# A graph network on one core: TensorE's work behind the neighbour sums moved into both branches of a choice

### What is the reference?

```python
# 1250 nodes of 512 features, 21250 edges (src, dst)
neigh = segment_sum(x[src], dst)                 # the neighbour sums
rst = (1 + eps) * x + neigh
h = maximum(rst @ W1 + b1, 0) @ W2 + b2          # 512 -> 1024 -> 512
x = layernorm(x + h + x)
cond = silu(emb(noise) @ f_w1 + f_b1) @ f_w2 + f_b2
for i in range(4):                               # four attention blocks over the same graph
    y = cond_layer_norm(x, cond, ...)
    x = x + sparse_attention(y, src, dst, ...)   # 4 heads
    y = cond_layer_norm(x, cond, ...)
    x = x + relu(y @ m_w1[i] + m_b1[i]) @ m_w2[i] + m_b2[i]
x = layernorm(x + x_before_the_blocks)
```

### Which lines change?

The code that followed the choice becomes the body of a function, `behind_sums`, and is called at the end of each of the two branches. Its text is the same but for the indentation.

```diff
+            def behind_sums():
+
+                PARTS = ((1, 0), (0, 1), (0, 0))
...
+                for kind, a, b in l0.jobs:
+                    if kind in STEPS or kind in ("XT", "NB"):
+                        continue
+                    bank = bank_of(l0, (kind, a, b), zero_now)
...
+                products(qkv0, zero_now, 0)
+                for i in range(L - 1):
+                    c = now(i)
+                    attention(c)
+                    products(wo_m1, c, 2 * i + 1)
+                    products(m2_qkv, c, 2 * i + 2)
+                attention(last)
+                products(wo_m1, last, 2 * L - 1)
+                products(m2_last, last, 2 * L)
+
             with pe.If(most_quads <= EXACT // (HOT * ET)):
                 neighbour_sums((lambda R, k: x_high[0:R, k, :], lambda R, k: x_low[0:R, k, :]), lambda part: part.bitcast(F32R))
+                behind_sums()
             with pe.Else():
                 neighbour_sums((lambda R, k: x_high[0:R, k, :].bitcast(F32), lambda R, k: x_low[0:R, k, :].bitcast(F32)),
                                lambda part: part)
-
-
-            PARTS = ((1, 0), (0, 1), (0, 0))
...
-            for kind, a, b in l0.jobs:
...
-            products(qkv0, zero_now, 0)
...
-            products(m2_last, last, 2 * L)
+                behind_sums()
```

More of the change, by code:

```diff
@@ L1526, in neighbour_sums, with three_passes, scores, weigh @@
                         mine.then_inc(made, 1)
+            def behind_sums():
+                PARTS = ((1, 0), (0, 1), (0, 0))
+                def three_passes(to, left, right, first=True, final=True):
+                    for n, (a, b) in enumerate(PARTS):
+                        mine = mm(to, left(a), right(b), start=first and n == 0, stop=final and n == 2)
+                    return mine
+                for kind, a, b in l0.jobs:
+                    if kind in STEPS or kind in ("XT", "NB"):
+                        continue
+                    bank = bank_of(l0, (kind, a, b), zero_now)
+                    if kind == "C1":
+                        pe.wait_ge(cond_act, 2)
+                        pe.wait_ge(small_in, 16 * (4 * QUARTERS + 1))
+                        for n in range(2):
+                            mine = mm(bank[0:64, 0:PIECE], f_first[:, n, :],
+                                      emb[:, 2 + n, a * PIECE:(a + 1) * PIECE], start=(n == 0), stop=(n == 1))
+                    elif kind == "C2":
+                        pe.wait_ge(cond_dve, 4)
+                        cn = quarter(a)[1]
+                        mine = mm(bank[0:16, 0:cn], f_second[:, a, :], emb[0:64, 4, 0:cn], start=True, stop=True)
+                    elif kind == "H":
+                        c0, cn = GROUPS[b]
+                        if (a, b) == (0, 0):
+                            pe.wait_ge(w1_low_done, KD)
+                        if a == 0:
+                            pe.wait_ge(rst_low_done, KD * (b + 1))
+                        for k in range(KD):
+                            mine = three_passes(bank[:, 0:cn], lambda n: (w1_high, w1_low)[n][:, k, a * P:(a + 1) * P],
+                                                lambda n: (rst_high[b][:, k, :], rst_low[:, k, c0:c0 + cn])[n], k == 0, k == KD - 1)
+                    mine.then_inc(made, 1)
+                def scores(u, i):
+                    g, h, k = UNITS[u]
+                    R = rows(2 * g + k)
+                    gh = u // 2
+                    if k == 0:
+                        pe.wait_ge(q_ready, i * GH + gh + 1)
+                    if u >= 1:
+                        pe.wait_ge(masked, i * U + u)
+                    for b, (c0, cn) in enumerate(GROUPS):
+                        mine = three_passes(ps[0:R, b, 0:cn], lambda n: q_parts[:, gh % 2, n, k * P:k * P + R],
+                                            lambda n: kh[:, n, h, c0:c0 + cn])
+                    mine.then_inc(scored, 1)
+                def weigh(gh, part, i):
+                    g, h = gh // H, gh % H
+                    wd = rows(2 * g) + rows(2 * g + 1)
+                    weights = (i * U + 2 * gh + 1) * 2 + part + 1
+                    pe.wait_ge(p_high, weights)
+                    if part == 0:
+                        if gh == 0:
+                            pe.wait_ge(v_ready, i * NT + NT)
+                        if gh >= 1:
+                            pe.wait_ge(head_out, i * GH + gh)
+                    place = turned_places(gh, part).start - HALVES[part][0]
+                    for n, (a, b) in enumerate(((1, 0), (0, 0), (0, 1))):
+                        if b == 1:
+                            pe.wait_ge(p_ready, weights)
+                        for t in HALVES[part]:
+                            left = (v, v_low)[a][0:rows(t), t, h * P:(h + 1) * P]
+                            mine = mm(sums(gh, wd), left, pT[0:rows(t), b, place + t, 0:wd], start=(n == 0 and t == 0),
+                                      stop=(n == 2 and t == NT - 1))
+                    if part == 1:
+                        mine.then_inc(summed, 1)
+                def products(jl, c, norm):
+                    for kind, a, b in jl.jobs:
+                        if kind == "AV":
+                            for part in range(2):
+                                weigh(GH - 1, part, c.block)
+                        if kind == "S0":
+                            pe.wait_ge(dve_out, c.dve + jl.dve_out["V", NT - 4, 0])
+                            scores(0, c.block + 1)
+                        if kind in STEPS or (kind, a) == ("WO", 0):
+                            continue
+                        if kind == "WO" and a == 2:
+                            pe.wait_ge(head_out, c.block * GH + GH)
+                        bank = bank_of(jl, (kind, a, b), c)
+                        if kind in ("FS", "FB"):
+                            R = rows(a)
+                            if a == 0 and kind == "FS":
+                                pe.wait_ge(film_ready, norm + 1)
+                                if jl is qkv0:
+                                    pe.wait_ge(cond_dve, 7)
+                            c0 = 0 if kind == "FS" else D
+                            mine = mm(bank[0:R, :], cond[:, a * P:a * P + R], film[:, c0:c0 + D], start=True, stop=True)
+                        elif kind == "Y":
+                            R = rows(a)
+                            if a == 0:
+                                pe.wait_ge(w2_low_done, H1 // P)
+                            pe.wait_ge(hid_low, a + 1)
+                            for k in range(H1 // P):
+                                mine = three_passes(bank[0:R, :], lambda n: hid[:, a % 2, n, k, 0:R],
+                                                    lambda n: (w2_high[:, k % KD, k // KD * D:(k // KD + 1) * D], w2_low[:, k, :])[n],
+                                                    k == 0, k == H1 // P - 1)
+                        elif kind == "T":
+                            R = rows(a)
+                            pe.wait_ge(dve_out, c.dve + jl.dve_out["FB", a, 0])
+                            for k in range(KD):
+                                mine = nc.tensor.transpose(bank[:, k * P:k * P + R], y[0:R, a % 3, k * P:(k + 1) * P],
+                                                           ident[0:R, 0:R])
+                        elif kind in ("Q", "K", "M1"):
+                            c0, cn = GROUPS[b]
+                            p = w_place(kind)
+                            if (a, b) == (0, 0):
+                                pe.wait_ge(w_ready, w_parts(kind, c.block))
+                            if a == 0 and kind != "K":
+                                pe.wait_ge(dve_out, c.dve + jl.dve_out["T", TILES_OF[b][-1], 0])
+                            for k in range(KD):
+                                mine = three_passes(bank[:, 0:cn], lambda n: w[:, p, n, k, a * P:(a + 1) * P],
+                                                    lambda n: yT[:, n, k, c0:c0 + cn], k == 0, k == KD - 1)
+                        else:
+                            mine = tile_product(kind, a, bank, c)
+                        mine.then_inc(made, 1)
+                def tile_product(kind, a, bank, c):
+                    R = rows(a)
+                    p = w_place(kind)
+                    left = yT if kind == "V" else kh
+                    if a == 0:
+                        pe.wait_ge(w_ready, w_parts(kind, c.block))
+                    if kind == "WO":
+                        pe.wait_ge(o_ready, c.block * NT + a + 1)
+                    if kind == "M2":
+                        pe.wait_ge(h_ready, c.block * 3 * KD + KD * (min(a // 4, 2) + 1))
+                    for k in range(KD):
+                        mine = three_passes(bank[0:R, :], lambda n: left[:, n, k, a * P:a * P + R],
+                                            lambda n: w[:, p, n, k, :], k == 0, k == KD - 1)
+                    return mine
+                def attention(c):
+                    i = c.block
```

(64 more changed lines are left out.)

### What did one profiled run look like?

One profiled execution on the slowest core, in us unless ns is written; L12 is line 12 of the kernel. 1 busy time (PEld: TensorE's weight loads), 2 busy tenths in 40 slices (PEclk: granted clock), 3 DMA queues, 4 the chain that ended last, 5 costly groups with the idle time before them and its releaser, 6 DMA issues.

```text
span 1756.9 us, 32326 instructions
## 1 busy us (share of the span) xinstructions
PE 1718.3 (98%) x11894; PEld 1516.8 (86%) x11894; DVE 1210.8 (69%) x2215; ACT 802.0 (46%) x1322; POOL 555.4 (32%) x887
## 2 busy tenths in 40 slices
PE   7999999999999999999999999999999999999998
PEld 6998788888999788889998888899988887999877
DVE  6996459457787765477777573677766836777685
ACT  4667332136666231256663412466634123666531
POOL 1002513313333722033337330233354402233473
PEclk9999999999999999999999999999999999999999
DMA  4003311311111313121113122112130312111221
GB/s 133 1 1 131 131 43 43 126 69 43 47 46 31 117 31 122 44 64 46 46 31 96 55 83 83 46 46 61 31 99 25 100 53 75 39 46 61 68 92 71
DMA packets 64714, 113.07 MB, mean 64 GB/s; under 512 B 15254, under 2 KB 25622, under 8 KB 64576
## 3 DMA queue, kind: packets, MB, share of 16 engines
q1 hardware_dynamic: 64576, 111.22, 19.3%
HBM read 89.19 MB, written 22.00 MB: 63 GB/s over the span
## 4 chain that ended last, share of the span: by engine, by line
PE 91%; DVE 4%; issue 2%; DMA 1%; POOL 1%; DVEq 1%; ACT 0%; ACTq 0%; SPq 0%; POOLq 0%
PE ps L1539 59%; PE ps L1599 15%; PE ps L1692 6%; PE ps L1489 4%; PE ps L1524 2%; PE ps L1624 2%; PE ps L1638 2%; DVE masked_s L1261 1%; DMA x<-in_x_dram 1%; DVE hot L1089 1%; DVE pT L1245 0%; DVE v_low L1229 0%; DVE x_low L1110 0%; DMA x<-x_spill 0%; PE ps L1460 0%
## 5 line engine op out<-in xcount | busy, mean ns | idle before, releaser
L1245 DVE TENSOR_TENSOR pT<-ps,pT 128x640 fp32r<-128x640 f32 (+1 forms) x320 | 243.8, 803 | 162.3 <-ACT pT L1003 162.3
L1539 PE MATMUL ps<-yT,w 128*128 128x512 f32 (+1 forms) x1728 | 330.0, 352 | 0.0
L1003 ACT CAST pT<-ps 128x640 fp32r<-128x640 f32 (+1 forms) x320 | 202.5, 685 | 259.7 <-PE ps L1692 253.8
L1539 PEld LDWEIGHTS ps<-yT,w 128*128 128x128 f32 x1728 | 280.6, 189 | 44.8
L1539 PE MATMUL ps<-kh,q_parts 128*128 128x512 f32 (+3 forms) x1440 | 312.0, 361 | 7.2 <-DVE small L1261 7.2
L1539 PEld LDWEIGHTS ps<-kh,q_parts 128*128 128x128 f32 (+1 forms) x1440 | 244.2, 186 | 53.9 <-issue 5.9
L1539 PE MATMUL ps<-w,kh 128*128 128x512 f32 (+1 forms) x960 | 237.6, 399 | 7.2 <-POOL kh L739 7.2
L1539 PEld LDWEIGHTS ps<-w,kh 128*128 128x128 f32 (+1 forms) x960 | 175.4, 187 | 47.4 <-DVE x L1363 8.0
L1599 PE MATMUL ps<-pT,v 128*128 128x256 f32 (+3 forms) x1600 | 215.6, 281 | 0.0
L940 ACT ACTIVATE s<-masked_s,small 128x1250 f32 (+1 forms) x156 | 211.3, 1354 | 0.0
L1599 PEld LDWEIGHTS ps<-pT,v 128*128 128x128 f32 (+1 forms) x1600 | 200.2, 190 | 0.0
(11 more groups left out here) (192 smaller groups left out, 2540.3 us busy)
## 6 DMA issues: line engine op xcount, KB each, us to landing
mask<-mask_dram SPq DMA_DIRECT2D x24, 640.0 KB, 5.1
x_spill<-x SPq DMA_DIRECT2D x36, 256.0 KB
x<-x_spill SPq DMA_DIRECT2D x36, 256.0 KB, 5.4
rep<-rec_dram SPq DMA_DIRECT2D x64, 128.0 KB, 3.3
w_raw<-in_L_gnn_m_w_dram SPq DMA_DIRECT2D x8, 1024.0 KB, 5.9
mask_y<-mask_dram SPq DMA_DIRECT2D x12, 640.0 KB, 5.3
mask_dram<-mask_out SPq DMA_DIRECT2D x10, 640.0 KB, 2.9
x<-in_x_dram SPq DMA_DIRECT2D x2, 2304.0 KB
```

Of the source, the lines that this page charges most:

```text
L1003: nc.scalar.copy(pT[:, 0, turned_places(gh, half), k * P:k * P + R], turn_bank(half, R)).then_inc(p_high, 1)
L1245: nc.vector.tensor_tensor(pT[:, 1, places, k * P:k * P + R], turn_bank(half, R), pT[:, 0, places, k * P:k * P + R].bitcast(F32), ALU.subtr ...
L1539: mine = mm(to, left(a), right(b), start=first and n == 0, stop=final and n == 2)
```

### What were the times without the change?

| what | before |
|---|---|
| median of three runs | 1757.74 us (1755.12 to 1758.2) |
| the profiled execution | 1758.62 us |
| span in its trace | 1756.9 us |
| TensorE matmuls (PE) busy | 1718.3 us, 98% of the span |
| share of PE in the chain that ended last | 91% |
| VectorE, ScalarE, GpSimd busy | 69%, 46%, 32% |
| last neighbour-sum matmuls begin, ten of them | 178.61 us, for 1.28 us |
| last matmuls of all: begin, run for | 1737.82 us, 12.90 us |
| last VectorE instruction: begins, runs for | 1753.67 us, 0.55 us |

### What happened to the run time?

About level: a run takes 0.24% less time than it did.

The changed kernel takes 1752.74 us, the median of seven runs (1749.76 to 1754.91), against 1756.57 us for the kernel before in seven runs (1753.27 to 1759.05). The ratio is 0.9976, with a 95% interval of 0.9965 to 0.9986, so a gain between 0.14% and 0.35%. The profiled execution of the changed kernel took 1753.16 us, and its span is 1751.3 us.

What follows compares the result with a forecast made beforehand. The prediction took TensorE to bound the kernel; 2.6 us of idle time plus 1.7 us of clock made 4.3 us, all but a few tenths carried to the end, giving 1753.6 us, range 1750.8 to 1756.6.

Steps and rivals of the forecast that it cites:

- TensorE bounds the kernel, and what it gains is carried on: Whole kernel: TensorE, busy 98% of the span, bounds it; all but a few tenths of 4.3 us reach the end.
- The gap is the jump, and not the wait for VectorE that the trace names: Between neighbour sums and hidden layer: TensorE's 2.60 us idle is the jump over the second branch, not waiting for rst_low.
- The gap costs 2.6 us: Between neighbour sums and hidden layer: removing TensorE's idle time there saves 2.6 us.
- It is "the jump" that costs: Behind the neighbour sums: jumping from the first branch's end over the second one makes the 2.60 us gap.
- The clock falls behind the gap, 1.7 us, and without the gap it does not: Right after the gap: TensorE's clock falls to half, losing 1.7 us; without the idle time before it, no such fall.
- The moved jump is hidden: At the kernel's end: last matmul at 1750.72 us plus 2.6 us is 1753.3, while VectorE works until 1754.22.
- New stalls by the longer program, three or four of them, to 1762 us: TensorE's program, twice as long and elsewhere: three or four gap-sized issue stalls would give 1762 us; chance of slower 0.05.

### Why was the prediction right, and what it took for certain that is not?

The main cause of the measured outcome: the jump from the end of the first branch over the second left TensorE without instructions for 2.6 us in the middle of unbroken work, and the change took that gap away. The first hidden product begins at 179.65 us in place of 182.48 us. With the choice gone altogether the kernel took 1751.24 us against 1756.75 us for the kernel before, and with the jump moved behind the hidden layer a gap of 1.81 us stood there instead and none behind the sums.

- **TensorE bounds the kernel, and what it gains is carried on.** Right. The changed kernel's TensorE is 4.45 us ahead at 250 us, and the median fell by 3.8 us, from 1756.57 to 1752.74, where a fall of 4.1 us was forecast.
- **The gap is the jump, and not the wait for VectorE that the trace names.** Right. The trace of before held rst_low to have released the first hidden product; in the changed kernel this product begins at 179.65 us, before that run of rst_low begins at 180.22 us. "Issue", which the trace gives for the weight load of the same matmul, was the truer name.
- **The gap costs 2.6 us.** Right in size. Apart from what the clock took, the mean time fell by 2.3 us, from 1749.8 to 1747.5 us.
- **It is "the jump" that costs.** True only of a jump to a far target. When the second branch held a single instruction the jump was still there, the first hidden product began at 179.65 us as in the changed kernel, and the kernel took 1750.60 us. With the far jump, one 16 KB packet of the instruction queue starts where the last neighbour sum ends, at 179.94 us, and TensorE's weight load follows 2.5 us later; without it there is no packet at this place. The cost is that of fetching a target that lies far ahead. The Trainium skill, "Runtime: NRT & Kernel Launch", section "Instruction fetch mechanics", has it that instructions are fetched ahead in sequence and that a taken branch to a target outside of what is held waits for a DMA of the target's page. By that rule a near target is free and a far one is not, and the traces agree, with no gap for the one and 2.60 us for the other.
- **The clock falls behind the gap, 1.7 us, and without the gap it does not.** Wrong as a certainty, and this is the weak step of the sum. It was read from a single execution: a second trace of the kernel before has the same gap, 2.54 us, and full clock behind it. Equal idle time without a jump, 2.44 us, was followed by no fall in its trace; with 3.04 us of it the clock was at half for almost 7 us. Over the runs the kernel before lost 6.8 us to the clock (29 runs) and the changed one 5.0 us (7 runs). The difference of 1.8 us has the size that was forecast, but as an estimate from the scatter of the runs it could be anything from 0.1 to 3.3 us, and a fall of 1.7 us in every second execution, as in the two traces, would make only 0.9 us. So that the size came out so well is partly luck. The changed kernel and the two others without a gap (no choice, and the jump over one instruction) lost 4.2 us together in 24 runs, which is clearly less than 6.8; but the kernel that idled for 2.44 us without a jump lost 5.1 us. That kernels with the far jump behind the sums lose more is shown, that they lose it behind this gap is not.
- **The moved jump is hidden.** Right as far as can be seen. Its two packets come at 1741.9 and 1745.0 us, the last matmuls of the changed kernel end at 1745.16 us and VectorE's last instruction at 1748.67 us, and with no jump in it at all the kernel has the same rest, 1747.6 against 1747.5 us.
- **New stalls by the longer program, three or four of them, to 1762 us.** They didn't come. TensorE's program behind the sums stands there twice, but what runs of it has no new gap: the idle time of the weight loads of the common matmul line that the trace calls issue fell from 9.2 us in 14 pieces, the longest 2.8, to 6.4 us in 13, the longest 0.9, and the instruction queue moved 88 packets before and after.

That the time came out 0.9 us below the forecast of 1753.6 us is no gain beyond it: the forecast was counted from 1757.74 us, the median of three runs, and seven runs of the kernel before gave 1756.57 us.

What stays open is how surely the clock falls behind a gap of 2.4 to 2.6 us, since it was seen at this place in one trace of before and not in the other, and where the kernels with the far jump lose the rest of their clock. That the gap behind the hidden layer was only 1.81 us is explained by its packet, which started 0.7 us ahead of the end of the last matmul; why it could start earlier there, no run shows.

### What carries over to other kernels?

A choice between two long branches in the middle of a busy engine's program costs that engine the fetch of the far target, here 1.8 to 2.6 us of idle time for a taken jump, and a fall of the clock may add 1.7 us; let the jump end where the engine has nothing to do, or keep the branch that is jumped over short, since over a single instruction it was free. When a trace names a releaser, count whether the semaphore really needed that instruction. And take a fall of the clock seen in one trace as one draw: compare the clocks over several runs before it goes into a sum.

### What did the runs show of the hardware that was not expected?

- Of two executions of one program, with the same gap of TensorE at the same time (2.60 and 2.54 us, ending at 182.5 and 182.3 us), one ran at half clock, matmuls of 0.63 us for 0.39, from 183.5 to 186.9 us, and the other did not. The three short waits at the start of an attention, 0.70, 0.66 and 0.77 us, were followed by half clock from 395 us on in the changed kernel, and waits of the same lengths by none in the kernel before. The Trainium skill, "TensorE: Matmul & The Clock Gate", section "Part 1: The HAM clock gate", says that the watch on activity isn't tied to the start of the kernel, so that the same kernel meets it at different phases. That the two executions differ fits this; the phase itself no trace shows.
- The clock can fall while TensorE stands idle. With 3.04 us of idle time it was at half from about 182.2 us, and the first matmul came at 182.82 us.
- The clock makes much of the spread of this kernel's times. The fastest run of the changed kernel, 1749.76 us, lists a clock of 0.999, the slowest, 1754.91 us, one of 0.995; 0.004 of the span is 7 us, and the three digits leave that uncertain by up to 1.8 us.
- From the start of the packet that a far jump brings to TensorE's next weight load it took 2.5 us in three traces (2.51, 2.53 and 2.48 us). How much of it is idle time depends on how far ahead of the last matmul's end the packet starts.
- A far jump brings two packets of 16 KB more on the instruction queue, whatever it passes over: 88 with the jump over the 240 matmuls of the second branch, 88 with the one over a second copy of nearly all the rest, 86 with a jump over one instruction and 86 with none.
